# Expert and feed-forward layers: the second product moves 512 tokens, its input scaled on the way, and the experts are summed in one bank

## The chip, the cores and the metric

The kernel runs on the eight NeuronCores of one Trainium2 chip, the same program on every core. A core has five engines that run apart and meet at semaphores: TensorE (PE in the profile, its weight loads apart as PEld), VectorE (DVE), ScalarE (ACT), GpSimd (POOL) and SyncE (SP, which issues the DMAs here). The metric is the device time in microseconds (us) of the slowest core for one execution of the whole program.

## The reference

Four layers, each an attention part and a feed-forward part, are applied to 2 sequences of 1024 tokens of width 128, all in float32. Core k works on the sequence k // 4; the last layer is divided among the four cores of a sequence (256 tokens each). The change touches the feed-forward parts alone:

```
e1   out = sum over 8 experts of  cw[:, e] * (gelu(x @ w1[e].T) @ w2[e].T)            width 128, threshold router
f20  out = gelu(x @ w1 + b1) @ w2 + b2                                               width 512, no router
f21  the same with other weights
e3   y_e = gelu(x @ w_in[e] + b_in[e]) @ w_out[e] + b_out[e]; out = sum cw * y_e      width 128, best 2 of 8
e5   h = layernorm(x, ln_g[e], ln_b[e]); h = gelu(h @ w1[e] + b1[e])
     out = sum over e of  combine[..., e] * (h @ w2[e] + b2[e])                      width 512, best 2 of 8
e7   u = x @ W1[e] + b1[e]; act = u1 * sigmoid(u2); y = act @ W2[e] + b2[e]           width 256, best 1 of 8
```

`cw` is the weight of each expert for each token, zero for experts that the router did not choose. Every expert is computed for every token.

## The kernel before

The program is a row of stages; a stage is one block in which each engine has its own list of instructions, and the next stage starts when all engines have ended. The six stages e1, f20, f21, e3, e5 and e7 are calls of `moe_stage` (line 1856 on). Tokens lie in tiles of 128. A group is 512 tokens (TG = 4 tiles, NG = 2 groups), in e7 256 tokens (2 tiles, 1 group). The stage goes through units: group by group, and in each group expert by expert (16 units in e1, e3, e5, 2 in f20 and f21, 8 in e7).

A unit has three steps. `first` (L1917): for each of nf blocks of 128 hidden features, one matmul with w1 as the stationary operand and 512 tokens as the moving one, into banks 0 to 3. ScalarE evacuates each with its activation into `hid` (L1977; in e7 sigmoid L1973, and VectorE multiplies, L2006). `second` (L1932): for each tile of 128 tokens and each of no blocks, one matmul with 128 tokens of `hid` stationary and w2 (128 columns) moving, so the result in bank 4 or 5 has tokens on its partitions. `add` (L2020): VectorE multiplies each tile of the bank by the token's expert weight, a number per partition, and adds it to the stream, 4 instructions of 128x128 a unit (unweighted, one of 128x512, L2016).

TensorE's order is first(e), then second(e-1). In e1 all 16 `first` lie ahead, inside the router's search. The bias b2 of the weighted stages is one matmul a group (L1955), whose operands are the turned expert weights (L1951, copied by L2039) and b2 spread out by GpSimd (L1983); VectorE adds it to the stream (L2046). In f20 and f21 a matmul with one row (L1928) puts b2 into the bank. In e5 VectorE applies ln_g and ln_b for each expert (L1996, `shift`). ScalarE gives the first 4 permits for banks with an increment of a semaphore (L1963) that stands behind the router's exponential in its list.

One float32 matmul has two MATMUL and two LDWEIGHTS records in the trace: the 480 matmuls of L1932 are 960 records.

Of the kernel before, what the change touches and what calls it, by code (L numbers as in the profile page):

```python
# [13 lines left out]
ALU = mybir.AluOpType  # L14
# [15 lines left out]
NE = 8  # L30
# [1827 lines left out]
def moe_stage(c, name, src_t, w, dst, nf, func, experts=NE, weighted=True, gated=False, affine=False, load=None, router=None):  # L1858

# [8 lines left out]
    bank_of = lambda i: c.bank(i)[:, 0:W]  # L1868
    no = nf // 2 if gated else nf
    cv = c.carver  # L1870
    mark = cv.at
    early = router is not None and router["kind"] == "threshold"
    hid = cv.take(NG * experts if early else 2, no, W)
    sig = cv.take(2, W) if gated else None
    inp = cv.take(2, W) if affine else None
# [4 lines left out]
    bufs = 2 if experts > 1 else 1  # L1880
    shared = "b2" in w and weighted
    BIAS_AT = 2
    own = "b2" in w and not weighted
    if shared:
        cw_rows, b2_rows = cv.take(P)[0:NT * NE, :], cv.take(NT, P)[0:NT * NE]
    names = "input hidden read_act read_dve summed added cw_turned cw_copied b2_spread b2_summed b2_added"
    with c.stage(name, names + (" " + ROUTER_NAMES if router else "")) as (block, sems):
        s_in, s_h, s_ra, s_rd, s_y, s_add, s_ct, s_cc, s_bs, s_by, s_ba = sems[0:11]
        route_pool, route_tensor, route_scalar, route_vector = router_programs(c, sems[11:], **{"src_t": src_t, **router}) if router else [lambda eng: None] * 4
        s_cw = sems[-1]  # L1890
        unit = lambda g, e: g * experts + e
        slot = lambda g, e: unit(g, e) if early else e % 2
# [7 lines left out]
        @block.tensor  # L1900
        def _(pe):
            pe.sem_inc(s_h, 2 * nf)
            pe.sem_inc(s_y, bufs)

            def first(g, e):
                u = unit(g, e)
                src = src_t[:, bass.ds(g * W, W)]
                if affine:
                    pe.wait_ge(s_in, u + 1)
                    src = inp[:, e % 2, :]  # L1910
                for q, f in enumerate(order):

                    if gated:
                        pe.wait_ge(s_rd if q % 2 else s_ra, 2 * u + q // 2 + 1)
                    else:
                        pe.wait_ge(s_ra, u * nf + q + 1)
                    nc.tensor.matmul(bank_of((e * nf + q) % 4), w1(e, f), src, start=True, stop=True).then_inc(s_h, 1)  # L1917

            def second(g, e):
                u = unit(g, e)  # L1920
                pe.wait_ge(s_add, u + 1)
                if gated:
# [12 lines left out]

            if early:
                for e in range(experts):
                    first(0, e)
                route_tensor(pe, lambda k: first(1, k) if k < experts else None)
                pe.wait_ge(s_cw, 1)  # L1940
            else:
                route_tensor(pe)
            for g in range(NG):
                for e in range(experts + 1):
                    if e < experts and not early:
                        first(g, e)
                    if e == BIAS_AT and shared:
                        if g == 0:
                            if router:
                                pe.wait_ge(s_cw, 1)  # L1950
                            nc.tensor.transpose(c.bank(7)[0:NT * NE, 0:P], c.cw_flat[:, 0:NT * NE], c.ident[:]).then_inc(s_ct, 1)  # L1951
                        pe.wait_ge(s_cc, 1)
                        pe.wait_ge(s_bs, 1)
                        pe.wait_ge(s_ba, g + 1)
                        nc.tensor.matmul(bank_of(6), cw_rows, b2_rows.rearrange("p a b -> p (a b)")[:, bass.ds(g * W, W)],  # L1955
                                         start=True, stop=True).then_inc(s_by, 1)
                    if e >= 1:
                        second(g, e - 1)

        @block.scalar  # L1960
        def _(act):
            route_scalar(act)
            act.sem_inc(s_ra, 2 if gated else 4)  # L1963
            for g in range(NG):
                for e in range(experts):
                    u = unit(g, e)
                    for q, f in enumerate(order):
                        if gated and q % 2:
                            continue
                        act.wait_ge(s_h, 2 * nf + u * nf + q + 1)  # L1970
                        if gated:
                            act.wait_ge(s_rd, 2 * u + q // 2 + 1)
                            nc.scalar.activation(sig[:, q // 2, :], bank_of((e * nf + q) % 4), ACT.Sigmoid, bias=b1(e, f)).then_inc(s_ra, 1)  # L1973
                        else:
                            if not early:
                                act.wait_ge(s_y, u + 1)
                            nc.scalar.activation(hid[:, slot(g, e), f, :], bank_of((e * nf + q) % 4), func, bias=b1(e, f)).then_inc(s_ra, 1)  # L1977

        @block.gpsimd
        def _(pool):  # L1980
            route_pool(pool)
            if shared:
                nc.gpsimd.tensor_tensor(b2_rows, w["b2"][0:NT * NE].unsqueeze(1).to_broadcast([NT * NE, NT, P]),  # L1983
                                        c.own_tile[0:NT * NE, 0:NT].unsqueeze(2).to_broadcast([NT * NE, NT, P]), ALU.mult).then_inc(s_bs, 1)

        @block.vector
        def _(dve):
            dve.sem_inc(s_add, bufs)
            if shared:
                dve.sem_inc(s_ba, 1)  # L1990
            if gated:
                dve.sem_inc(s_rd, 2)

            def shift(g, e):
                dve.wait_ge(s_h, (unit(g, e) + 1) * nf)
                nc.vector.tensor_scalar(inp[:, e % 2, :], src_t[:, bass.ds(g * W, W)], w["ln_g"][:, e:e + 1],  # L1996
                                        w["ln_b"][:, e:e + 1], ALU.mult, ALU.add).then_inc(s_in, 1)

            def gate_up(g, e):
                u = unit(g, e)  # L2000
                for q in (1, 3):
                    f = order[q]
                    dve.wait_ge(s_h, 2 * nf + u * nf + q + 1)
                    dve.wait_ge(s_ra, 2 + 2 * u + q // 2 + 1)
                    dve.wait_ge(s_y, u + 1)
                    nc.vector.scalar_tensor_tensor(out=hid[:, slot(g, e), f, :], in0=bank_of((e * nf + q) % 4), scalar=b1(e, f),  # L2006
                                                   in1=sig[:, q // 2, :], op0=ALU.add, op1=ALU.mult).then_inc(s_rd, 1)

            def add(g, e):
                u = unit(g, e)  # L2010
                dve.wait_ge(s_y, u + 1 + bufs)
                dve.wait_ge(s_add, u + bufs)
                bank = bank_of(4 + e % 2)
                if not weighted:
                    d = flat(dst)[:, bass.ds(g * W, W)]
                    nc.vector.tensor_tensor(d, d, bank, ALU.add).then_inc(s_add, 1)  # L2016
                    return
# [5 lines left out]
                ins.then_inc(s_add, 1)  # L2023

            if affine:
                for e in range(2):
                    shift(0, e)
            if router:
                route_vector(dve)
                dve.wait_ge(s_cw, 1)  # L2030
# [456 lines left out]
```

## Time and profile before

| | |
|---|---|
| time, median of 3 runs | 1610.94 us (1603.5 to 1615.26) |
| span of the profiled execution (slowest core, 4) | 1606.1 us |
| the eight cores in it | 1593.2 to 1606.1 us |
| PE, DVE, ACT, POOL busy | 74%, 60%, 36%, 20% of the span |
| the six stages of `moe_stage`, first L1917 or L1932 to last add | 251.2 us in all |

A busy share is the mean over stages with different limits, so it says nothing about these six: each is to be read from its own stretch. The time by the clock between the starts of two records is what counts; the duration of a matmul record contains its way through the array and overlaps its neighbours. PEclk is the granted clock of TensorE, 1.00 at 2.4 GHz and 0.50 at 1.2 GHz.

### The profile page before, as it was taken

Reading aid. Unit: us, or ns where it says so; the run is one execution under the profiler, and the core shown is the slowest. Engines: PE = TensorE matmul, PEld = TensorE weight load, DVE = VectorE, ACT = ScalarE, POOL = GpSimd, SP = SyncE. Lnnn points to the kernel's source line nnn. Section 1 sums busy time; section 2 is a strip of 40 time slices with the busy share of each in tenths; the row PEclk is TensorE's granted clock in tenths of the full one; section 3 lists DMA queues with packets and bytes.
Section 4 is the critical chain, followed back from the end, with each engine's and each line's share of the span. In section 5 each row is a group of like instructions: output and inputs, shape, how many; then the busy total and the mean of one; then the engine's idle time right before and its main releaser. Section 6 shows DMA issues by size and latency. Waiting matters only on the chain. (4 is left out here: it accounts for less than half of the span.)

```text
span 1606.1 us, 15850 instructions; the slowest of 8 cores (1593.2 to 1606.1 us)
## 1 busy us (share of the span) xinstructions
PE 1194.6 (74%) x5499; PEld 612.8 (38%) x5499; DVE 959.1 (60%) x1807; ACT 571.9 (36%) x855; POOL 317.0 (20%) x172
## 2 busy tenths in 40 slices
PE   5936566666557768687784999689946999668997
PEld 2312222222224546455541344356732343332346
DVE  2379999999986764263465777242247674335304
ACT  2873333333313021322321355543330456411233
POOL 0135666566620034043002000000010000000000
PEclk9966877977876686787785699989975799755557
DMA  3000000000002000000125010000053000012000
GB/s 103 1 0 0 0 0 0 0 0 0 0 32 98 1 29 1 1 1 1 37 111 126 2 31 2 8 1 1 1 182 78 15 18 2 3 40 60 1 1 4
DMA packets 11854, 39.77 MB, mean 25 GB/s; under 512 B 3774, under 2 KB 8254, under 8 KB 9438
## 3 DMA queue, kind: packets, MB, share of 16 engines
q1 hardware_dynamic: 11774, 38.76, 8.2%
q8 instruction: 44, 0.72, 0.2%
q14 instruction: 36, 0.29, 0.1%
HBM read 34.02 MB, written 4.26 MB: 24 GB/s over the span
## 5 line engine op out<-in xcount | busy, mean ns | idle before, releaser
L324 PE MATMUL psum<-products,constants 128*128 128x512 f32 x256 | 187.8, 876 | 131.1 <-DVE products L526 131.1
L521 DVE TENSOR_TENSOR_SCAN scratch<-scratch 128x1024 f32<-128x1024 f32 x64 | 278.7, 4355 | 2.5 <-POOL scratch L470 2.5
L1222 DVE TENSOR_REDUCE small<-psum 128x1 f32<-128x512 f32 (+3 forms) x384 | 193.9, 553 | 95.9 <-PE psum L1110 64.5
L470 POOL TENSOR_TENSOR scratch<-scratch,normed 128x1024 f32<-128x1024 f32 x64 | 212.9, 3327 | 150.1 <-DVE scratch L521 144.1
L443 ACT ACTIVATE scratch<-weights,small 128x1024 f32<-128x1024 f32 x64 | 73.6, 1149 | 216.9 <-DVE scratch L521 216.9
L324 PEld LDWEIGHTS psum<-products,constants 128*128 128x128 f32 x256 | 60.9, 262 | 222.3 <-DVE products L526 171.8
L1932 PEld LDWEIGHTS psum<-weights,scratch 128*128 128x128 f32 x960 | 118.8, 199 | 23.8 <-issue 17.2
L1932 PE MATMUL psum<-weights,scratch 128*128 128x128 f32 x960 | 123.8, 285 | 1.5 <-DVE expert_weights L1853 0.5
L2020 DVE SCALAR_TENSOR_TENSOR x_stream<-psum,expert_weights,x_stream 128x128 f32<-128x128 f32 x192 | 54.1, 344 | 98.1 <-PE psum L1932 86.5
L1110 PE MATMUL psum<-weights 72*128 72x512 bf16 (+3 forms) x192 | 70.3, 424 | 50.1 <-DMA weights<-q_parts 45.1
L1977 ACT ACTIVATE scratch<-psum,weights 128x512 f32<-128x512 f32 x96 | 66.0, 687 | 107.4 <-PE psum L1917 107.4
L1168 ACT ACTIVATE scratch<-psum 128x1024 f32<-128x1024 f32 (+1 forms) x64 | 56.0, 916 | 115.3 <-PE psum L1092 115.3
L1917 PE MATMUL psum<-scratch,weights 128*128 128x512 f32 (+1 forms) x192 | 77.3, 552 | 3.9 <-ACTq L1963 2.2
L526 DVE TENSOR_TENSOR products<-scratch,normed_again 128x1024 f32<-128x1024 f32 x64 | 78.4, 1225 | 2.2
L637 POOL TENSOR_TENSOR scratch<-products 128x512 f32<-128x512 f32 (+1 forms) x11 | 13.4, 1218 | 303.0 <-DVE products L627 175.5
L1110 PE MATMUL psum<-scratch 72*128 72x512 bf16 (+3 forms) x192 | 68.0, 388 | 4.5 <-DVE scratch L1202 2.1
L1917 PE MATMUL psum<-normed_t,weights 128*128 128x512 f32 x96 | 62.1, 775 | 6.6 <-ACTq L1963 6.6
L1113 PE MATMUL psum<-constants_bf 128*128 128x128 bf16 x256 | 63.9, 252 | 0.0
L306 PE MATMUL psum<-scratch,part_rows_bf 96*128 96x512 bf16 x128 | 46.5, 449 | 21.5 <-ACT normed L433 16.9
L1090 PE MATMUL psum<-weights 75*128 75x512 bf16 (+3 forms) x192 | 55.1, 370 | 9.7 <-issue 3.5
L1457 DVE TENSOR_REDUCE small<-psum 128x1 f32<-128x512 f32 x48 | 32.3, 689 | 48.1 <-PE psum L1384 24.8
L1110 PEld LDWEIGHTS psum<-weights 72*128 72x128 bf16 x192 | 20.4, 110 | 92.6 <-DMA weights<-q_parts 45.5
(352 smaller groups left out, 1969.9 us busy)
## 6 DMA issues: line engine op xcount, KB each, us to landing
weights<-in_retention SPq DMA_DIRECT2D x1, 5068.5 KB, 16.9
weights<-in_gated_layer SPq DMA_DIRECT2D x1, 5036.5 KB, 16.9
weights<-k_parts SPq DMA_DIRECT2D x24, 192.0 KB
weights<-in_wide_experts SPq DMA_DIRECT2D x1, 4193.0 KB, 14.6
k_parts<-scratch SPq DMA_DIRECT2D x18, 128.0 KB, 2.4
weights<-q_parts SPq DMA_DIRECT2D x12, 192.0 KB
scratch<-k_parts SPq DMA_DIRECT2D x12, 192.0 KB
scratch<-q_parts SPq DMA_DIRECT2D x12, 192.0 KB
```

Source lines behind the costliest of these rows:

```text
L324: ins = nc.tensor.matmul(c.bank(SUM_BANK + GB * k + g), c.ident, read[:, unit % 2, g * GRP:(g + 1) * GRP], start=False, stop=n == NSTATE - 1)
L443: nc.scalar.activation(decay[:, unit % 2, :], delta[b][:, k, :], ACT.Exp, scale=neg_a[:, k, n:n + 1]).then_inc(s_dec, 1)
L470: nc.gpsimd.tensor_tensor(inp[:, unit % 2, :], du[b][:, k, :], b_all[:, turn % 2, :], ALU.mult).then_inc(s_inp, 1)
L521: nc.vector.tensor_tensor_scan(state[:, unit % 2, :], decay[:, unit % 2, :], inp[:, unit % 2, :], 0.0, ALU.mult, ALU.add).then_inc(s_st, 1)
L526: nc.vector.tensor_tensor(read[:, unit % 2, :], state[:, unit % 2, :], c_all[:, turn % 2, :], ALU.mult).then_inc(s_rd, 1)
L1110: ins = nc.tensor.matmul(bank[:, 0:hi - lo], q_buf[r][0:PROD_ROWS, h * SEQ + i * P:h * SEQ + n], k_buf[r][0:PROD_ROWS, h * SEQ + lo:h * SE ...
L1113: ins = nc.tensor.matmul(bank[:, hi - lo - P:hi - lo], c.ident_bf, mask, start=False, stop=True, skip_group_check=True)
L1168: nc.scalar.activation(dst[:, h % 2, 0:w], banks.rearrange("p a b -> p (a b)")[:, 0:w], ACT.Exp, scale=SCORE_SCALE).then_inc(s_exp, 1)
L1222: nc.vector.tensor_reduce(dst, bank[:, 0:hi - lo], AX.X, ALU.max, negate=True).then_inc(s_max, 1)
L1917: nc.tensor.matmul(bank_of((e * nf + q) % 4), w1(e, f), src, start=True, stop=True).then_inc(s_h, 1)
L1932: ins = nc.tensor.matmul(bank[:, t * P:(t + 1) * P], hid[:, slot(g, e), f, t * P:(t + 1) * P], w2(e, f), start=(f == 0 and not own), stop= ...
L1977: nc.scalar.activation(hid[:, slot(g, e), f, :], bank_of((e * nf + q) % 4), func, bias=b1(e, f)).then_inc(s_ra, 1)
```

## The change

`second` now holds w2 stationary and moves 512 tokens of `hid` (one matmul a block instead of four), so its result has features on the partitions. All 8 experts of a group accumulate in one bank (6 or 7). Since a token's weight is then no longer a number per partition, it is spread over the partitions: the expert weights are turned once (`turn_weights`, 8 transposes and 2 copies to `cw_t`, 8 x 512 each), and for each unit a matmul of 8 rows by 512 tokens (`spread`) fills bank 4 or 5 with expert e's weight on every partition; VectorE multiplies `hid` by that bank in place (`scale`, no blocks a unit). At the end of a group ScalarE copies the bank out (`copy_sum`), TensorE turns it (`turn_sum`, 4 transposes) and VectorE adds it once to the stream. The last group does this in two halves. b2 is a matmul of 8 rows into the same bank. The units issued ahead are 8 in e3, 3 in e5 and 1 in f20, f21 and e7; the e5 `shift` goes to GpSimd; the first four matmuls wait for no permit.

```diff
         @block.tensor
         def _(pe):
...
-                pe.wait_ge(s_add, u + 1)
-                if gated:
-                    pe.wait_ge(s_rd, 2 + 2 * (u + 1))
-                else:
-                    pe.wait_ge(s_ra, 4 + (u + 1) * nf)
-                bank = bank_of(4 + e % 2)
-                if own:
-                    nc.tensor.matmul(bank, c.ident[0:1, 0:1].to_broadcast([1, P]),
-                                     w["b2"].unsqueeze(1).to_broadcast([1, TG, P]), start=True, stop=False, skip_group_check=True)
-                for t in range(TG):
-                    for f in range(no):
-                        ins = nc.tensor.matmul(bank[:, t * P:(t + 1) * P], hid[:, slot(g, e), f, t * P:(t + 1) * P], w2(e, f),
-                                               start=(f == 0 and not own), stop=(f == no - 1), skip_group_check=own)
+            def spread(u):
+                g, e = divmod(u, experts)
+                pe.wait_ge(s_wc, max(g + 1, min(NG, u + 1)))
+                if u >= 2:
+                    pe.wait_ge(s_sc, (u - 1) * no)
+                nc.tensor.matmul(bank_of(SPREAD_AT + u % 2), c.ident[0:NE, e:e + 1].to_broadcast([NE, P]), cw_t[:, g * W:(g + 1) * W],
+                                 start=True, stop=True).then_inc(s_spr, 1)
+
+            def second(u):
+                g, e = divmod(u, experts)
+                bank = bank_of(SUM_AT + g)
...
+                for f in range(no):
+                    if weighted:
+                        pe.wait_ge(s_sc, u * no + f + 1)
+                    else:
+                        pe.wait_ge(s_ra, u * nf + f + 1)
+                    ins = nc.tensor.matmul(bank, w2(e, f), hid[:, u % HELD, f, :], start=e == 0 and f == 0 and not biased,
+                                           stop=e == experts - 1 and f == no - 1)
                 ins.then_inc(s_y, 1)
...
+            for u in range(UNITS):
+                if weighted and u + 1 < UNITS:
+                    spread(u + 1)
+                if not early and u + AHEAD < UNITS:
+                    first(u + AHEAD)
+                second(u)
+                for g in range(NG - 1):
+                    if u == last_of(g) + 1:
+                        turn_sum(g)
+            turn_sum(NG - 1)
...
         @block.vector
         def _(dve):
...
-                for t in range(TG):
-                    d = flat(dst)[:, bass.ds(g * W + t * P, P)]
-                    ins = nc.vector.scalar_tensor_tensor(out=d, in0=bank[:, t * P:(t + 1) * P],
-                                                         scalar=c.cw_flat[:, bass.ds(g * TG * NE + t * NE + e, 1)], in1=d,
-                                                         op0=ALU.mult, op1=ALU.add)
+                    h = hid[:, u % HELD, f, :]
+                    nc.vector.tensor_tensor(h, h, bank_of(SPREAD_AT + u % 2), ALU.mult).then_inc(s_sc, 1)
```

TensorE's list in e3 before, at the stage's start. L1917 is `first`, L1932 `second`, L1951 and L1955 the bias; a float32 matmul stands once here.

```order
-L1917 MATMUL psum<-normed_t,weights 128x512 x2
-L1932 MATMUL psum<-weights,scratch 128x128 x4
-L1917 MATMUL psum<-normed_t,weights 128x512
-L1951 MATMUL psum<-constants,expert_weights 64x128
-L1955 MATMUL psum<-scratch 128x512
-L1932 MATMUL psum<-weights,scratch 128x128 x4
-L1917 MATMUL psum<-normed_t,weights 128x512
```

A unit is one `first` and four short matmuls of `second`. The next piece is TensorE in e1 behind the router (all `first` are done): the removed row, and the start of what stands there now. L1918 is `turn_weights`, L1926 `spread`, L1942 `second`.

```order
-L1932 MATMUL psum<-weights,scratch 128x128 x64
+L1918 MATMUL psum<-constants,expert_weights 8x128 x8
+L1926 MATMUL psum<-scratch,constants 128x512 x2
+L1942 MATMUL psum<-scratch,weights 128x512
+L1926 MATMUL psum<-scratch,constants 128x512
+L1942 MATMUL psum<-scratch,weights 128x512
```

64 matmuls of 128 columns became 16 of 512, and 16 further ones of 512 columns (`spread`) stand between them, one ahead of each. VectorE in e1, behind the same router; L2025 copies the turned weights, L2046 is `scale`, L2052 the add to the stream.

```order
-L2020 SCALAR_TENSOR_TENSOR x_stream<-psum,expert_weights,x_stream 128x128 x64
+L2025 COPY scratch<-psum 8x512 x2
+L2046 TENSOR_TENSOR scratch<-scratch,psum 128x512 x10
+L2052 TENSOR_TENSOR x_stream<-x_stream,psum 128x512
+L2046 TENSOR_TENSOR scratch<-scratch,psum 128x512 x6
+L2052 TENSOR_TENSOR x_stream<-x_stream,psum 128x256 x2
```

The 64 short instructions behind `second` became 16 long ones ahead of it, and three adds.

## Rows read from the trace of the kernel before

**Rows 1.** Busy time by stretch: e1, f20, f21, e3, e5, e7.

```profile
core 4: us, PE busy (x) PEld busy (x) DVE busy (x) ACT busy (x) POOL busy (x), PEclk, DMA share, GB/s
544.30:566.30 22.00, 19.58 (x128) 16.88 (x128) 18.02 (x64) 0.00 (x0) 0.00 (x0) 0.93 0.00 1
655.60:678.90 23.30, 20.65 (x84) 13.10 (x84) 1.37 (x2) 6.78 (x9) 0.00 (x0) 0.83 0.00 1
754.30:777.70 23.40, 20.80 (x84) 13.25 (x84) 1.38 (x2) 6.78 (x9) 0.00 (x0) 0.82 0.00 1
789.20:824.70 35.50, 33.56 (x165) 21.82 (x165) 23.92 (x76) 12.53 (x18) 0.00 (x0) 0.94 0.01 1
1055.10:1175.90 120.80, 117.40 (x645) 82.97 (x645) 31.01 (x93) 45.45 (x66) 0.00 (x0) 0.98 0.00 1
1576.10:1602.30 26.20, 25.10 (x131) 21.72 (x131) 15.19 (x43) 9.38 (x19) 0.00 (x0) 0.89 0.00 1
```

**Rows 2.** Timeline (start, duration, engine, line), one unit of e3.

```profile
798.48 1.05 PE L1932 MATMUL psum<-weights,scratch 128*128 128x128 f32 x8
...
799.37 1.02 PE L1917 MATMUL psum<-normed_t,weights 128*128 128x512 f32 x2
...
800.23 1.05 PE L1932 MATMUL psum<-weights,scratch 128*128 128x128 f32 x8
```

**Rows 3.** Timeline, e1 behind the router.

```profile
544.35 4.33 PEld L1932 LDWEIGHTS psum<-weights,scratch 128*128 128x128 f32 x24 [0.75 <-DVE expert_weights L1853]
...
561.39 0.97 PEld L1932 LDWEIGHTS psum<-weights,scratch 128*128 128x128 f32 x8 [0.26 <-DVE x_stream L2020]
562.62 0.97 PEld L1932 LDWEIGHTS psum<-weights,scratch 128*128 128x128 f32 x8 [0.26 <-DVE x_stream L2020]
```

**Rows 4.** Timeline, TensorE in the first layer: a matmul of 8 rows.

```profile
47.13 3.70 PE L291 MATMUL psum<-scratch,weights 8*128 8x512 f32 x8
50.75 13.98 PE L274 MATMUL psum<-normed_t,scratch 128*128 128x512 f32 x32
```

**Rows 5.** Timeline, TensorE in e5 around the bias matmul of 64 rows.

```profile
1127.62 3.60 PE L1917 MATMUL psum<-scratch,weights 128*128 128x512 f32 x8
...
1131.15 1.12 PE L1955 MATMUL psum<-scratch 64*128 64x512 f32 x2
...
1132.20 3.84 PE L1932 MATMUL psum<-weights,scratch 128*128 128x128 f32 x32
...
1135.88 3.60 PE L1917 MATMUL psum<-scratch,weights 128*128 128x512 f32 x8
```

**Rows 6.** Timelines: single instructions near to the new ones.

```profile
799.05 0.69 DVE L2046 TENSOR_TENSOR x_stream<-x_stream,psum 128x512 f32<-128x512 f32 x1
...
1589.77 0.41 DVE L2046 TENSOR_TENSOR scratch<-scratch,psum 128x256 f32<-128x256 f32 x1
...
505.33 0.29 DVE L1819 COPY scratch<-psum 128x128 f32<-128x128 f32 x1 [0.43 <-PE psum L1759]
...
1049.40 1.19 POOL L1748 TENSOR_SCALAR scratch<-normed_t,weights 128x1024 f32<-128x1024 f32 x1 [112.77 <-POOLq L68]
...
1573.32 0.47 ACT L190 ACTIVATE scratch<-psum,weights 128x256 f32<-128x256 f32 x1 [0.57 <-PE psum L169]
```

**Rows 7.** Timeline, TensorE at the start of e5 and of e3.

```profile
1055.21 9.21 PE L1917 MATMUL psum<-scratch,weights 128*128 128x512 f32 x16 [0.98 <-ACTq L1963]
...
1064.26 3.73 PE L1932 MATMUL psum<-weights,scratch 128*128 128x128 f32 x32
...
789.29 2.93 PE L1917 MATMUL psum<-normed_t,weights 128*128 128x512 f32 x3 [2.36 <-ACTq L1963]
```

**Rows 8.** Timeline, TensorE in f20.

```profile
662.41 1.09 PE L1928 MATMUL psum<-weights,constants 1*128 1x512 f32 x2 [0.87 <-ACT scratch L1977]
...
663.44 3.84 PE L1932 MATMUL psum<-weights,scratch 128*128 128x128 f32 x32
...
671.58 1.09 PE L1928 MATMUL psum<-weights,constants 1*128 1x512 f32 x2 [0.87 <-ACT scratch L1977]
...
672.60 5.47 PE L1932 MATMUL psum<-weights,scratch 128*128 128x128 f32 x32
```

More of the change, by code:

```diff
@@ L1879, in moe_stage @@
     order = [2, 0, 3, 1] if gated else list(range(nf))
[L1880 to L1886, printed above, removed]
+    biased = "b2" in w
+    last_of = lambda g: (g + 1) * experts - 1
+    parts_of = lambda g: [(0, TG)] if g + 1 < NG else [(0, TG // 2), (TG // 2, TG)]
+    copies_before = lambda g: sum(len(parts_of(x)) for x in range(g))
+    turned_bank = lambda g, i: c.bank(SPREAD_AT + i if g + 1 == NG else SUM_AT + g)
+    names = "input hidden read_act read_dve spread scaled summed weights_turned weights_copied sum_copied sum_turned added"
     with c.stage(name, names + (" " + ROUTER_NAMES if router else "")) as (block, sems):
-        s_in, s_h, s_ra, s_rd, s_y, s_add, s_ct, s_cc, s_bs, s_by, s_ba = sems[0:11]
-        route_pool, route_tensor, route_scalar, route_vector = router_programs(c, sems[11:], **{"src_t": src_t, **router}) if router else [lambda eng: None] * 4
+        s_in, s_h, s_ra, s_rd, s_spr, s_sc, s_y, s_wt, s_wc, s_sumc, s_sumt, s_add = sems[0:12]
+        route_pool, route_tensor, route_scalar, route_vector = router_programs(c, sems[12:], **{"src_t": src_t, **router}) if router else [lambda eng: None] * 4
         s_cw = sems[-1]
-        unit = lambda g, e: g * experts + e
-        slot = lambda g, e: unit(g, e) if early else e % 2
         @block.sync
@@ new lines, in first, with turn_weights @@
+                    if gated and u:
+                        pe.wait_ge(s_rd if q % 2 else s_ra, 2 * (u - 1) + q // 2 + 1)
+                    elif m >= 4:
+                        pe.wait_ge(s_ra, m - 3)
+                    nc.tensor.matmul(bank_of(m % 4), w1(e, f), src, start=True, stop=True).then_inc(s_h, 1)
+            def turn_weights(g):
+                for t in range(TG):
+                    at = (g * TG + t) * NE
+                    ins = nc.tensor.transpose(c.bank(SPREAD_AT + g)[0:NE, t * P:(t + 1) * P], c.cw_flat[:, at:at + NE], c.ident[:])
+                ins.then_inc(s_wt, 1)
@@ L1940, in _ @@
-                pe.wait_ge(s_cw, 1)
+                    first(e)
+                route_tensor(pe, lambda k: first(experts + k) if k < experts else None)
             else:
                 route_tensor(pe)
[L1943 to L1958, printed above, removed]
+                for u in range(AHEAD):
+                    first(u)
@@ new lines, in _ @@
+            if weighted:
+                if router:
+                    pe.wait_ge(s_cw, 1)
+                for g in range(NG):
+                    turn_weights(g)
+                spread(0)
+            for u in range(UNITS):
[7 more added lines that the diff above has]
+                        turn_sum(g)
@@ L1962, in _, with evacuate, copy_sum @@
             route_scalar(act)
[L1963 to L1977, printed above, removed]
+            def evacuate(u):
+                g, e = divmod(u, experts)
+                for q, f in enumerate(order):
+                    if gated and q % 2:
+                        continue
+                    act.wait_ge(s_h, u * nf + q + 1)
+                    if gated:
+                        if u:
+                            act.wait_ge(s_rd, 2 * (u - 1) + q // 2 + 1)
+                        nc.scalar.activation(sig[:, q // 2, :], bank_of((u * nf + q) % 4), ACT.Sigmoid, bias=b1(e, f)).then_inc(s_ra, 1)
+                    else:
+                        if u >= HELD:
+                            act.wait_ge(s_y, u - HELD + 1)
+                        nc.scalar.activation(hid[:, u % HELD, f, :], bank_of((u * nf + q) % 4), func, bias=b1(e, f)).then_inc(s_ra, 1)
+            def copy_sum(g):
+                act.wait_ge(s_y, last_of(g) + 1)
+                for lo, hi in parts_of(g):
+                    nc.scalar.activation(total[:, g, lo * P:hi * P], c.bank(SUM_AT + g)[:, lo * P:hi * P], ACT.Copy).then_inc(s_sumc, 1)
+            for u in range(UNITS):
+                evacuate(u)
+                for g in range(NG - 1):
+                    if not early and u == min(last_of(g) + AHEAD, UNITS - 1):
+                        copy_sum(g)
+            for g in range(0 if early else NG - 1, NG):
+                copy_sum(g)
         @block.gpsimd
@@ L2028, in _ @@
             if router:
                 route_vector(dve)
[L2030 to L2049 removed]
+            if weighted:
+                if router:
+                    dve.wait_ge(s_cw, 1)
+                for g in range(NG):
+                    copy_weights(g)
@@ L2050, in moe_stage @@
+            for u in range(UNITS):
+                if gated:
+                    gate_up(u)
+                if weighted:
+                    scale(u)
+                    for g in range(NG - 1):
+                        if u == last_of(g) + 2:
+                            add(g)
+            for g in range(0 if not weighted else NG - 1, NG):
+                add(g)
     cv.at = mark
```

119 lines of the change are left out of this document (53 added, 66 removed).

## The prediction

> **What bounds the kernel now.** I read first the busy times of the six stages. In all of them TensorE is busy 86 to 97% of the stretch (19.58 of 22.0 us in e1, 33.56 of 35.5 in e3, 117.40 of 120.8 in e5), and no other engine over 82% [rows 1]. A busy matmul row can hide waits, so I then took the timelines for start-to-start times. In e3 a unit takes 800.23 - 798.48 = 1.75 us, with nothing between: eight records of `second` last 799.37 - 798.48 = 0.89 us and two of `first` 0.86 us [rows 2]. So e3 and e5 are bound by TensorE's columns. In e1, where all `first` are done, a unit takes 562.62 - 561.39 = 1.23 us: 0.97 of TensorE and 0.26 waiting for VectorE's `add` [rows 3]. e1 is bound by VectorE, with 0.34 us of TensorE to spare (1.23 - 0.89). In f20 and f21 TensorE waits 0.87 us for ScalarE ahead of each bias matmul [rows 8], and in each of the six stages it starts at half clock.
>
> **What `second` gives back.** 480 matmuls of 128 columns become 120 times 512 columns. Four short ones take 0.89 us, one long one 0.86 [rows 2]: 0.03 x 120 = 3.6 us, no more. The number of columns is the same, and the short matmuls already run end to end at 0.111 us a record, their weight loads beneath them.
>
> **What `spread` costs.** It is 56 new matmuls, 48 of 512 columns and 8 of 256. The trace has a matmul of 8 rows and 512 columns: eight records from 47.13 to the next line's start at 50.75, 3.62 us or 0.43 a record beside a rest of 0.2 [rows 4]. Few rows save nothing: 0.86 us each, 0.43 in e7, 48 x 0.86 + 8 x 0.43 = 44.7 us in all.
>
> The rest of 0.2 is a second cost. In e5 a matmul of 64 rows stands among matmuls of 128. Eight records of `first` are 3.43 us, so the short-row matmul could start at 1131.05 and starts at 1131.15; from there to the next it is 1.05 us for 0.86 of columns; and the 32 records behind it take 3.68 where 32 x 0.111 = 3.57 is their time [rows 5]. The changeover costs 0.10 + 0.19 + 0.11 = 0.40 us. I charge this for each excursion to short rows: 15 in e1 (the first two spreads stand together), 16 in e3 and 17 in e5 with their biases, 7 in e7, 2 in each of f20 and f21 as before. The trace has no excursion every two microseconds; its bounds are nothing and 0.40. I take 0.40, since 8 rows and 64 rows show the same rest.
>
> Changing the tiling mode drains the array, says the Trainium skill (TensorEngine Tiling (Array Packing), Key Properties). By that rule every spread pays, the trace agrees with 0.40 us, and the sum stays as below; without it the sum would be 20 us lower.
>
> **What lies beside.** `scale` is a 128x512 instruction with a bank as operand, 0.69 us [rows 6], once a unit in e1 and e3 in place of four adds, four times in e5: 0.69 of 2.1 us of TensorE, 0.69 of 3.0, 2.8 of 8.1. It is hidden, since spread(u) is issued a whole `second` ahead of the one that needs it. If the cover went, e1 would pay 0.69 us plus two signals a unit. The `shift` on GpSimd is half of a 1.19 us instruction, three units ahead. Hidden too.
>
> **Heads and tails.** Behind the router come 4 transposes, a copy of 8x512 and only then spread(0). A copy of 128 columns takes 0.29 us [rows 6], four times that is above and 0.29 below; the 0.69 of a two-operand instruction of this width lies between, and I take it. In e1 with the slow clock: 0.9 + 0.2 + 0.69 + 0.1 = 1.9 us. In e3 and e5 the 8 transposes (0.9) and 0.55 of waiting, 1.45. The tail is a copy of 256 columns (at most 0.47), two transposes, an add of 256 columns (0.41), the second half behind it and three signals: 2.0 us where 1.3 is now. The `turn_sum` inside costs 4 x 0.11 = 0.45. The first eight matmuls of e5 take 1064.26 - 1055.21 = 9.05 us for 6.9 of columns [rows 7]: 2.2 for the slow clock at each stage's start, as now. e1's first 24 records take 4.33 us for 2.67 [rows 3], 1.7. The first matmuls no longer wait for ScalarE's permit: e3 starts 1.8 us and e5 0.9 sooner of their idle 2.36 and 0.98 [rows 7].
>
> **Sum by stage**, each against its stretch [rows 1]:
> - e1: 1.9 + spreads 13.8 + 15 x 0.40 + seconds 13.8 + 0.45 + 1.7 + 2.0 = 39.6; was 22.0: +17.6.
> - e3: -1.8 + `first` 13.8 + 2.2 + 1.45 + 13.8 + 16 x 0.40 + 13.8 + 2 biases 1.7 + 0.45 + 2.0 = 53.8; was 35.5: +18.3.
> - e5: -0.9 + 55.0 + 2.2 + 1.45 + 13.8 + 17 x 0.40 + 55.0 + 1.7 + 0.45 + 2.0 = 137.5; was 120.8: +16.7.
> - e7: 13.8 + 2.2 + head 1.6 + spreads 3.4 + 7 x 0.40 + 6.9 + 0.4 + tail 1.4 = 32.5; was 26.2: +6.3.
> - f20 and f21: 6.9 + 2.2 + biases 1.7 + 2 x 0.40 + 6.9 + tail 2.0 = 20.5 each; were 23.3 and 23.4: -5.7. Here the change helps: the other group's `first` fills the 0.87 us waits, and the drop of the clock that made one group's 32 records 5.47 us where the other's were 3.84 [rows 8] has no idle time ahead of it any more.
>
> Together +53.2 us: 1606.1 becomes 1659.3. The three runs of before have their median 4.8 us above that execution, so I forecast 1610.9 + 53.2 = 1664 us.
>
> **The rivals.**
> - *The changeovers hide.* The 0.40 was seen where loads and waits meet; in a steady alternation the loads might slip beneath. All 51 new ones (15 + 14 + 15 + 7, two of before taken off in e3 and e5) for nothing: 1664 - 20 = 1644. Against it: the rest behind 8 rows [rows 4] and each side of the 64 rows [rows 5].
> - *The clock falls more often.* Each head now has a wait between dense matmuls, and e7 alternates short work. A fall costs 5.47 - 3.84 = 1.6 us [rows 8]; five to nine more make +8 to +15: 1672 to 1679. For it: f20 fell with 0.87 us of idle time ahead. Against: e5 ran at 0.98 over 120 us [rows 1].
> - *Not slower: the weight loads were what `second` waited for.* Then 960 loads become 256, and with 0.11 us from load to matmul as the price (the last part of the 0.40) 704 x 0.11 = 77 us come back: 1664 - 77 = 1587. It decides as soon as more than 53 / 704 = 0.076 us of a load was exposed. Against: a record and its load together take 0.111 us, of which 128 columns are already 0.107 by the 0.43 for 512 [rows 2].
> The Trainium skill (TensorE: Matmul & The Clock Gate, What overlaps and what doesn't) lets a weight load overlap matmuls in flight only for another row group, which would leave these exposed and speak for 1587. The trace does not bear that out.
> - *No change: the spreads run beside the others*, since they fill 8 of 128 rows. Then 44.7 + 20.4 fall away: 1599. Against: the 8-row matmuls took their full 0.43 us [rows 4], and the rows they use are also used by `second`.
>
> **How the numbers follow.** The forecast has 0.72, with a range of its own of 1656 to 1672 (the three runs of before spread over 12 us, and the heads are estimates). Hidden changeovers 0.11, more clock falls 0.11, exposed loads 0.03, spreads beside 0.03. A range of 1648 to 1680 holds the forecast, the clock rival and part of the hidden changeovers, and leaves out less than 2 in 10. One per cent, 16 us, is about what a measurement of this kernel can tell from no change: faster 0.03 (the loads), same 0.03 (1599 is 0.7% below), slower 0.94.
>
> **What would show it.** In e3 and e5 of after, the records of `spread` start to start 0.43 us apart, and about 1.25 us from one spread's start to a start of `second` behind it plus 0.1 lost ahead. In e1 units of 2.1 us (now 1.23), VectorE idle two thirds. e3 units of 3.0 us for the first eight and 2.1 for the rest. e1 near 40 us, e3 54, e5 138, e7 32, f20 and f21 20 to 21 each. Units of e1 at 1.75 would mean hidden changeovers; a shorter e5 would mean that loads were exposed. Wrong altogether would be a VectorE that TensorE waits for in every unit, or a clock below 0.9 in e5.

## The result, and the profile after

| | before | after |
|---|---|---|
| time, median of 5 runs of each, in turn on one chip | 1615.26 us | 1734.36 us |
| after / before | | 1.066 [1.0567, 1.0752] |
| span of the profiled execution | 1606.1 us (core 4) | 1707.8 us (core 2) |
| the eight cores in it | 1593.2 to 1606.1 us | 1668.7 to 1707.8 us |
| PE busy | 1194.6 us (74%) | 1308.1 us (77%) |

Two of the five runs of the kernel after fell in the chip's slower state, which the ratio leaves out and the median does not. The change makes the kernel slower, as forecast, but by about 107 us (0.066 x 1615) where 53 were forecast.

In the kernel after, L1913 is `first`, L1918 `turn_weights`, L1926 `spread`, L1934 the weighted bias, L1942 `second`, L1950 `turn_sum`, L2046 `scale`, L2052 the add. These are the six stages, to set beside [rows 1]: busy time by stretch, core 2, in the order e1, f20, f21, e3, e5, e7, with the granted clock as the figure behind POOL.

```profile
core 2: us, PE busy (x) PEld busy (x) DVE busy (x) ACT busy (x) POOL busy (x), PEclk, DMA share, GB/s
546.70:614.90 68.20, 67.06 (x80) 18.61 (x80) 13.79 (x21) 1.26 (x3) 0.00 (x0) 0.51 0.00 0
693.80:714.80 21.00, 20.25 (x44) 8.28 (x44) 1.35 (x3) 8.04 (x12) 0.00 (x0) 0.87 0.00 1
789.30:810.30 21.00, 20.30 (x44) 8.28 (x44) 1.35 (x3) 8.00 (x12) 0.00 (x0) 0.87 0.00 0
819.80:878.80 59.00, 57.52 (x116) 19.69 (x116) 18.71 (x33) 15.07 (x22) 0.00 (x0) 0.89 0.00 0
1110.00:1277.00 167.00, 165.70 (x309) 63.95 (x309) 47.92 (x84) 46.79 (x69) 9.25 (x12) 0.80 0.00 0
1671.20:1704.00 32.80, 31.00 (x118) 21.55 (x118) 16.47 (x47) 10.70 (x21) 0.00 (x0) 0.94 0.00 1
```

The same stretch of e5 on core 4:

```profile
core 4: us, PE busy (x) PEld busy (x) DVE busy (x) ACT busy (x) POOL busy (x), PEclk, DMA share, GB/s
1120.30:1258.70 138.40, 136.93 (x309) 55.06 (x309) 47.98 (x84) 46.78 (x69) 9.28 (x12) 0.98 0.00 0
```

| us | before [rows 1] | forecast | after, core 2 | off |
|---|---|---|---|---|
| e1 | 22.0 | 39.6 | 68.2 | +28.6 |
| f20, f21 | 23.3, 23.4 | 20.5 each | 21.0 each | +1.0 |
| e3 | 35.5 | 53.8 | 59.0 | +5.2 |
| e5 | 120.8 | 137.5 | 167.0 (core 4: 138.4) | +29.5 (+0.9) |
| e7 | 26.2 | 32.5 | 32.8 | +0.3 |

In every stage TensorE is busy 94% of the time or more, so it bounds them all, as forecast. Core 2 does not stand for all: e7 takes 7 us more on core 6, at a clock of 0.75, and e1 and e5 differ by core as told below. What sets e1 and e5 apart is the clock: 0.51 where e1 had 0.93, and 0.80 where e5 had 0.98. The six stages together grew by 369.0 - 251.2 = 117.8 us and the span by 101.7. The other 16 us lie in stages that the change does not touch. Ten of them are in the one ahead of f20, which took 70 us on this core after (623.7 to 693.8) and 80.5 on core 4 before (575.1 to 655.6), but 70 on cores 0, 1 and 2 of before as well: it differs by core, not by kernel.

**e1.** TensorE behind the router, core 2, timeline (start, duration, engine, line):

```profile
554.32 2.07 PE L1926 MATMUL psum<-scratch,constants 8*128 8x512 f32 x2
556.32 2.08 PE L1942 MATMUL psum<-scratch,weights 128*128 128x512 f32 x2
558.32 2.07 PE L1926 MATMUL psum<-scratch,constants 8*128 8x512 f32 x2
...
607.25 2.07 PE L1926 MATMUL psum<-scratch,constants 8*128 8x512 f32 x2
```

A unit takes 558.32 - 554.32 = 4.00 us, at 554 as at 607. No idle time stands in the rows: TensorE has work all the time and still stays at 1.2 GHz. Core 5 of the same execution:

```profile
581.43 2.08 PE L1942 MATMUL psum<-scratch,weights 128*128 128x512 f32 x2
583.30 1.06 PE L1950 MATMUL psum<-constants,scratch 128*128 128x128 f32 x4
584.29 1.42 PE L1926 MATMUL psum<-scratch,constants 8*128 8x512 f32 x2
...
586.70 1.12 PE L1926 MATMUL psum<-scratch,constants 8*128 8x512 f32 x2
...
588.80 1.12 PE L1926 MATMUL psum<-scratch,constants 8*128 8x512 f32 x2
```

Here the clock rises at about 585, where `second` and the `turn_sum` of the first group stand in a row, both of full height, and from then on a unit takes 588.80 - 586.70 = 2.10 us. The forecast had 2.12 (0.86 + 0.40 + 0.86). So the three terms of this unit were right at full clock, and the unit ran at the other level. On no core does it rise before that place. It does there on cores 3, 5 and 6 for the rest of the stage, on 1 and 7 for two units, and on 0, 2 and 4 not at all. Core 1:

```profile
587.89 1.25 PE L1926 MATMUL psum<-scratch,constants 8*128 8x512 f32 x2
...
590.13 1.12 PE L1926 MATMUL psum<-scratch,constants 8*128 8x512 f32 x2
...
592.80 2.07 PE L1926 MATMUL psum<-scratch,constants 8*128 8x512 f32 x2
```

It is up at 588 and down again by 592.8, with no idle time between.

VectorE waits, as forecast; by line, core 2, 546 to 618 us (count, busy and mean; then idle time before):

```profile
L2046 DVE TENSOR_TENSOR scratch<-scratch,psum 128x512 f32<-128x512 f32 x16 | 11.0, 687 | 46.9 <-PE psum L1926 46.9
```

**e5.** The same unit on core 2 and then on core 4:

```profile
1148.88 1.33 PE L1926 MATMUL psum<-scratch,constants 8*128 8x512 f32 x2
1150.14 4.49 PE L1913 MATMUL psum<-scratch,weights 128*128 128x512 f32 x8
1154.46 4.38 PE L1942 MATMUL psum<-scratch,weights 128*128 128x512 f32 x8
1158.76 1.33 PE L1926 MATMUL psum<-scratch,constants 8*128 8x512 f32 x2
```

```profile
1153.12 1.12 PE L1926 MATMUL psum<-scratch,constants 8*128 8x512 f32 x2
1154.17 3.70 PE L1913 MATMUL psum<-scratch,weights 128*128 128x512 f32 x8
1157.71 3.60 PE L1942 MATMUL psum<-scratch,weights 128*128 128x512 f32 x8
1161.23 1.12 PE L1926 MATMUL psum<-scratch,constants 8*128 8x512 f32 x2
```

9.88 us against 8.11, where 8.14 was forecast. The ratio, 1.22, is close to that of the clocks, 1.00 / 0.81 = 1.23; from 1130 to 1190 us cores 0 to 3, 6 and 7 had 0.80 to 0.83 granted and cores 4 and 5 had 1.00:

```profile
core 3: us, PE busy (x) PEld busy (x) DVE busy (x) ACT busy (x) POOL busy (x), PEclk, DMA share, GB/s
1130.00:1190.00 60.00, 60.00 (x111) 23.07 (x110) 14.88 (x24) 17.14 (x25) 4.61 (x6) 0.81 0.00 1
...
core 5: us, PE busy (x) PEld busy (x) DVE busy (x) ACT busy (x) POOL busy (x), PEclk, DMA share, GB/s
1130.00:1190.00 60.00, 60.00 (x137) 23.96 (x136) 17.42 (x29) 19.86 (x29) 5.38 (x7) 1.00 0.00 0
```

Two things are then to be explained: why the clock of e1 stays down, and what brings the 0.81 into e5.

### The profile page after: what moved, and what is told of

The parts are those of the page before. It is cut to its first block and busy times, and to the rows that moved or that the text cites. A ratio compares the mean times of both kernels' runs of the same rounds, so it can differ in the third digit from the quotient of the medians.

```text
span 1707.8 us, 14624 instructions; the slowest of 8 cores (1668.7 to 1707.8 us)
## 1 busy us (share of the span) xinstructions
PE 1308.1 (77%) x4967; PEld 576.9 (34%) x4972; DVE 961.5 (56%) x1707; ACT 578.5 (34%) x872; POOL 324.8 (19%) x185
## 5 line engine op out<-in xcount | busy, mean ns | idle before, releaser
L2046 DVE TENSOR_TENSOR scratch<-scratch,psum 128x512 f32<-128x512 f32 (+1 forms) x112 | 67.5, 644 | 171.4 <-PE psum L1926 171.4
L1942 PE MATMUL psum<-scratch,weights 128*128 128x512 f32 (+1 forms) x256 | 145.7, 704 | 0.2 <-DVE scratch L2046 0.2
L1913 PE MATMUL psum<-scratch,weights 128*128 128x512 f32 (+1 forms) x192 | 91.2, 629 | 0.3 <-PEq L68 0.3
L1942 PEld LDWEIGHTS psum<-scratch,weights 128*128 128x128 f32 x256 | 54.0, 224 | 85.2 <-issue 77.9
L1926 PE MATMUL psum<-scratch,constants 8*128 8x512 f32 (+1 forms) x112 | 77.7, 787 | 1.3 <-DVE scratch L2025 1.3
L1913 PE MATMUL psum<-normed_t,weights 128*128 128x512 f32 x96 | 63.5, 803 | 2.8 <-PEq L68 2.8
```

The source lines that it names most:

```text
L1913: nc.tensor.matmul(bank_of(m % 4), w1(e, f), src, start=True, stop=True).then_inc(s_h, 1)
L1926: nc.tensor.matmul(bank_of(SPREAD_AT + u % 2), c.ident[0:NE, e:e + 1].to_broadcast([NE, P]), cw_t[:, g * W:(g + 1) * W], start=True, stop= ...
L1942: ins = nc.tensor.matmul(bank, w2(e, f), hid[:, u % HELD, f, :], start=e == 0 and f == 0 and not biased, stop=e == experts - 1 and f == no ...
L2046: nc.vector.tensor_tensor(h, h, bank_of(SPREAD_AT + u % 2), ALU.mult).then_inc(s_sc, 1)
```

## The experiments

The theory: each `spread` has few rows, so it costs a changeover going in and one coming out, and it is these changeovers, one per microsecond or two, that keep e1's clock at 1.2 GHz. The rivals: it is the few rows themselves (less work in the array); it is the added 512 columns, whatever their shape; the clock of e1 is chance; and the long `second` has a part in it.

**1. Spreads of 64 rows.** The turned weights get rows of zeros up to 64, filled by GpSimd (not shown), and `spread` takes all 64. The bias matmul (L1934) keeps its 8 rows in runs 1 to 3.

```diff
-    cw_t = cv.take(NG * W)[0:NE, :] if weighted else None
+    cw_t = cv.take(NG * W)[0:64, :] if weighted else None
...
-                nc.tensor.matmul(bank_of(SPREAD_AT + u % 2), c.ident[0:NE, e:e + 1].to_broadcast([NE, P]), cw_t[:, g * W:(g + 1) * W],
+                nc.tensor.matmul(bank_of(SPREAD_AT + u % 2), c.ident[0:64, e:e + 1].to_broadcast([64, P]), cw_t[:, g * W:(g + 1) * W],
```

> The changed kernel with the turned expert weights padded by zeros to 64 partitions, so that each spread uses 64 rows instead of 8. Same number of columns, and still a changeover to and from 128 rows (0.40 us in the trace of before). Theory A (in e1 the clock stays at 1.2 GHz because matmuls of 8 rows count for little in what the chip takes for activity): the clock rises within the first ten microseconds of e1, units of 2.1 us instead of 4.0, e1 near 40 us instead of 68. Rival B (it is the gaps of the changeovers or the slow start that keep it down): e1 stays at 0.5 and near 68 us. For e5 theory C (the 0.81 clock there comes from dense matmuls alone, whatever the spreads are): no change, 138 to 167 us by core.

Measured: 1696.43 us, ratio 1.0425 [1.0348, 1.0502]. e1, core 7:

```profile
556.70 2.07 PE L1926 MATMUL psum<-scratch,constants 64*128 64x512 f32 x2
...
560.71 2.07 PE L1926 MATMUL psum<-scratch,constants 64*128 64x512 f32 x2
```

Still 4.01 us a unit, although eight times as many rows are in use, and on all eight cores the clock stays at 1.2 GHz through the first group, as with 8 rows. So the small number of rows alone does not explain the cold start. The rows do count where the clock is already up. With 8 rows the clock falls near the end of e3 on all eight cores (shown further below); here it doesn't on any of them, with the same changeovers in units of the same 2.1 us. e3 on core 7:

```profile
877.13 1.12 PE L1926 MATMUL psum<-scratch,constants 64*128 64x512 f32 x2
...
879.24 1.12 PE L1926 MATMUL psum<-scratch,constants 64*128 64x512 f32 x2
```

In the second half of e1 it is the same: with 64 rows the clock came up at the `turn_sum` on five cores and stayed up on all five; with single spreads of 8 rows it came up on eleven of the cores of two executions (after and run 6) and fell again on six. e5 took 137.1 to 138.6 us here, with 0.97 or more of the clock granted on all eight cores.

**2. Spreads of 128 rows.** The same edit with 128 in place of 64.

> The changed kernel with the expert weights padded to 128 partitions: each spread is a matmul of 128 rows, of which 120 are zeros, and no changeover is left. If 0.40 us a changeover is right, a unit of e1 is 1.72 us, one of e3 2.58 and one of e5 7.73 at full clock (measured in the changed kernel 2.11, 2.97 and 8.12). Theory A: e1 rises to full clock and takes about 33 us. Rival B (gaps): the same outcome, so this run prices the changeovers and the 64-row run tells A from B. Theory C: e5 falls to 0.81 on most cores as in the changed kernel; e5 then 131 us at full clock and 160 at 0.81. Whole kernel 45 to 60 us below the changed one.

Measured: 1662.51 us, ratio 1.0141 [1.0073, 1.0208]. e1, core 4:

```profile
549.79 2.57 PE L1926 MATMUL psum<-scratch,constants 128*128 128x512 f32 x4
552.28 1.13 PE L1942 MATMUL psum<-scratch,weights 128*128 128x512 f32 x2
553.25 1.02 PE L1926 MATMUL psum<-scratch,constants 128*128 128x512 f32 x2
...
554.96 1.02 PE L1926 MATMUL psum<-scratch,constants 128*128 128x512 f32 x2
```

The same columns, and the clock is up at about 551, 1 us behind the first spread here, and within 5 us on every core. A unit takes 554.96 - 553.25 = 1.71 us, just its 2 x 0.86 of columns: no changeover, and no weight load exposed. e1 took about 32 us. The added columns do not hold the clock down in e1; what does went away between 64 and 128 rows, and the changeover went with it. (The Trainium skill, TensorE: Matmul & The Clock Gate, What overlaps and what doesn't, lets a load overlap a matmul only for another row group; these rows have full-height matmuls end to end with their loads beneath, so here the measurement decides against it.)

**3. Spreads of 72 rows,** to narrow the step down; 72 in place of 64.

> The changed kernel with the turned expert weights padded by zeros to 72 partitions: each spread uses 72 rows. With 64 rows the changeover stood and e1 stayed at half clock; with 128 rows both the changeover and the cold stretch went. Theory G (changeovers are what holds the clock down in e1): if 72 rows need no changeover, e1 has units of 1.71 us at full clock, about 33 us in all, although only 72 of 128 rows are used. Theory A (the number of rows holds it down): 72 rows are hardly more than 64, so e1 stays at half clock, 3.4 us a unit, near 60 us. e5 132 us at full clock if there is no changeover, 138 if there is.

Measured: 1660.6 us, ratio 1.0277 [1.0221, 1.0333]. e1 and e5, core 4:

```profile
555.11 1.57 PE L1942 MATMUL psum<-scratch,weights 128*128 128x512 f32 x2
556.52 1.02 PE L1926 MATMUL psum<-scratch,constants 72*128 72x512 f32 x2
...
1154.05 1.02 PE L1926 MATMUL psum<-scratch,constants 72*128 72x512 f32 x2
...
1161.78 1.02 PE L1926 MATMUL psum<-scratch,constants 72*128 72x512 f32 x2
```

Eight rows more than in run 1, and both effects are gone: the clock rises at about 556, 8 us behind the first spread and within 9 us on every core, and the unit of e5 is 1161.78 - 1154.05 = 7.73 us. The changeover is then 8.11 - 7.73 = 0.38 us, forecast 0.40. At half clock it is 4.00 - 4 x 0.86 = 0.56 us. The likely cause is a change of the array's tiling, which no run shows directly. The Trainium skill (TensorEngine Tiling (Array Packing), Tiling Modes) has modes of 32, 64 and 128 rows, and the trace agrees, with 72 rows like 128 and 64 like 8. Runs 2 and 3 have nearly the same stages (e1 32 and 35 us, e5 132 in both at full clock); their ratios differ because before took 1626.58 us in the runs shared with run 2, on another chip, and 1613.52 in those shared with run 3.

**4. Half as many changeovers in e1, nothing else.** Two spreads stand together, then two `second`.

```diff
...
+                elif u % 2 == 0:
+                    for v in (u + 1,) if u == 0 else ():
+                        spread(v)
+                second(u)
+                if early and u % 2 and u + 2 < UNITS:
                     spread(u + 1)
-                if not early and u + AHEAD < UNITS:
-                    first(u + AHEAD)
-                second(u)
+                    spread(u + 2)
```

> The changed kernel (8 rows in a spread) with e1's order alone changed: two spreads, then two seconds, so that e1 has half as many changeovers with the same matmuls. At 72 rows without changeovers e1 rose to full clock. If it is the share of time lost at changeovers that holds the clock down (0.6 us of each 4.0 us unit at half clock), halving it lets the clock rise in the first group: units of 1.9 us, e1 near 40 us. If any steady alternation of row sizes holds it down, e1 stays at half clock with 3.7 us a unit, near 60 us. e3, e5 and e7 as in the changed kernel at full clock (138 us in e5).

Measured: 1676.09 us, ratio 1.038 [1.0332, 1.0428]. Core 4:

```profile
576.15 2.27 PE L1926 MATMUL psum<-scratch,constants 8*128 8x512 f32 x4
...
580.70 1.98 PE L1926 MATMUL psum<-scratch,constants 8*128 8x512 f32 x4
...
584.52 1.98 PE L1926 MATMUL psum<-scratch,constants 8*128 8x512 f32 x4
```

The clock now rises inside the first group on all eight cores, at about 577 on this one, 30 us behind the first spread, and 8 us behind it on core 6. e1 took 38 to 49 us, against 56 to 68 with single spreads. Rows, columns and work are those of the changed kernel; the changeovers are halved, and with that the stretches of one height between them are doubled. With runs 1 to 3 this shows that the changeovers keep the clock of e1 down. Whether it is by the time lost at them (0.56 us of each 4.00) or by the short stretches between them, these runs don't tell apart.

**5. The changed kernel without the spreads.** Those of all units but the first two are left out, and `scale` multiplies by the weights of the first two experts, so the sum over experts is not the reference's.

```diff
+                if u >= 2:
+                    return
                 pe.wait_ge(s_wc, max(g + 1, min(NG, u + 1)))
-                if u >= 2:
-                    pe.wait_ge(s_sc, (u - 1) * no)
...
-                dve.wait_ge(s_spr, u + 1)
+                dve.wait_ge(s_spr, min(u + 1, 2))
```

> The changed kernel without the spreads of units 2 and on: banks 4 and 5 keep the weights of the first two experts, and scale reads those, so the experts' weights are left out of the computation from the third unit on. All else is as in the changed kernel. By the prices 0.86 + 0.40 us a spread, a unit at full clock is 6.87 us in e5 and 1.72 in e3. Theory A: e1 is warm, since only matmuls of 128 rows are left, and takes 0.86 us a unit or what VectorE allows (0.69), 20 us in all. Theory C: e5 falls to 0.81 as well, since what remains is dense work of 128 rows: 8.6 us a unit on the cores that fall. Rival F (the spreads bring on the 0.81): e5 stays at 1.00, near 118 us on every core.

Measured: 1613.49 us, ratio 0.9919 [0.9875, 0.9964]. Core 4, e1:

```profile
550.73 3.78 PE L1926 MATMUL psum<-scratch,constants 8*128 8x512 f32 x4
554.43 10.25 PE L1942 MATMUL psum<-scratch,weights 128*128 128x512 f32 x18
```

Nearly all that the change costs is in the spreads: without them the kernel as a whole is a little faster than before. Its stages are not all back at their old length, though. From TensorE's first matmul in the stage to its last, e1 takes 24 us where it took 21 before, e3 38.8 to 40.2 (34.1), e7 27.4 to 32.4 (24.2 to 25.7), and e5 119.5 to 122.4 (119.4 to 120.4). What is left in them is the turned weights, the first two spreads and the `turn_sum`. `second` in its long form shows no loss in e5, where it has most of its work. Counted in the same way on cores whose clock was at half for the same 5 us of e5, one of the 14 spreads left out costs (137.7 - 120.3) / 14 = 1.24 us with 8 rows (core 4 of after, core 1 here) and (132.2 - 120.3) / 14 = 0.85 with 72 (core 2 of run 3). Forecast were 1.26 and 0.86.

**6. The changed kernel again,** unedited.

> The changed kernel once more, unaltered, on this chip. Its e5 ran at 0.81 on six of eight cores in its profile, while the variants with 64 and 128 rows and without spreads were at full clock there on most or all cores. If the 0.81 belongs to the kernel: again 160 to 167 us in e5 on most cores. If it comes and goes: 138 us on most cores now, and the whole some 25 us shorter than 1734. e1 in either case 56 to 68 us.

Measured: 1714.59 us, ratio 1.059 [1.0504, 1.0675]. Here e5 ran at full clock on all eight cores; core 3, 1130 to 1190 us:

```profile
core 3: us, PE busy (x) PEld busy (x) DVE busy (x) ACT busy (x) POOL busy (x), PEclk, DMA share, GB/s
1130.00:1190.00 60.00, 60.00 (x136) 23.75 (x134) 18.02 (x29) 19.88 (x29) 5.37 (x7) 1.00 0.00 0
```

e1 was as cold as in the first execution: 0.50 from 552 to 580 us on all eight cores. So the slow e1 belongs to the kernel and the 0.81 in e5 does not come with every execution. Over all profiled executions it stood for 119 to 151 us of e5 on six cores of eight in the first of after, and for 61 us on two (cores 2 and 3) in run 2. On cores 4 to 7 of run 2 and cores 4 and 5 of runs 1 and 5 it stood for 5 to 7 us; in e5 of runs 3, 4 and 6 and of before, not at all. Outside e5 it came in stages that the change does not touch as well, on all cores of runs 1, 2 and 5 (15 us of the span and more), which were all taken on one chip, and on cores 6 and 7 of run 8.

**7. The new form for f20 and f21 alone.** These two stages have no spreads; the other four keep the old form.

```diff
-        moe_stage(c, f"f2{i}", c.ht, lw, c.x if i else c.a, 4, ACT.Gelu, experts=1, weighted=False)
+        moe_stage_summed(c, f"f2{i}", c.ht, lw, c.x if i else c.a, 4, ACT.Gelu, experts=1, weighted=False)
```

> The kernel before, with the new form in the two unweighted stages f20 and f21 only. The prices say that the new form costs where a spread is needed and gains where none is: 22.6 us of each stage's TensorE stretch became 20.3 in the changed kernel. Expected: 4 to 6 us below before, 0.3% (1% more where before has a fall of the clock in these stages). Rival: no difference that can be measured.

Measured: 1607.83 us, ratio 0.9961 [0.9938, 0.9984]: 6 us faster than before, and better than both kernels. The forecast for this part was -5.7. f20 takes 20.0 to 20.3 us from first to last matmul, against 22.4 to 22.7 before.

**8. That, and the first permits given ahead of the router's exponential, with the `shift` of e5 on GpSimd.**

```diff
-            route_scalar(act)
             act.sem_inc(s_ra, 2 if gated else 4)
+            route_scalar(act)
```

> As the kernel with the new form in f20 and f21 only, and in the four weighted stages, otherwise old, two parts of the change that need no spread: ScalarE gives the first permits ahead of the router's exponential, and the e5 shift runs on GpSimd. TensorE starts 1.8 us sooner in e3, 0.9 in e5, 1.2 in e7, and the wait of 1.67 us at the group change of e5 goes. Expected: a further 4 to 6 us, about 10 below before (0.6%). Rival: TensorE's earlier start is at half clock and is given back, under 3 us.

Measured: 1606.0 us, ratio 0.9961 [0.994, 0.9983]. Nothing beyond run 7 is to be seen; the 4 to 6 us more did not come, and the rival is the nearer one. In e3 the earlier start is given back in full:

```profile
783.75 3.75 PE L1917 MATMUL psum<-normed_t,weights 128*128 128x512 f32 x4 [0.60 <-ACTq L1962]
```

TensorE now waits 0.60 us there in place of 2.36, and from first to last matmul e3 takes 35.7 to 35.8 us on every core where it took 34.0 in run 7, at a mean clock of 0.93 against 0.95. e5 gained, 117.7 to 118.2 us against 119.0 to 120.3, and starts 0.97 us sooner; that is about 2 us, too little to be read from the whole kernel.

## Why the prediction was right, and where it was wrong

- **`second` gives back little** (-3.6 us): right in kind. In run 5, which has it nearly without spreads, no weighted stage is shorter than before; 3.6 us over the six stages is too little to be read from these runs.
- **A spread costs its columns and a changeover**: right at full clock. 2.10 us for a unit of e1 at full clock (forecast 2.12), 8.11 for one of e5 (8.14); in e3 of core 2 a unit of the first kind is 842.01 - 839.04 = 2.97 us (2.98):

```profile
839.04 1.12 PE L1926 MATMUL psum<-scratch,constants 8*128 8x512 f32 x2
...
842.01 1.12 PE L1926 MATMUL psum<-scratch,constants 8*128 8x512 f32 x2
```

- **`scale` and `shift` are hidden**: right. VectorE waits for L1926 before each `scale`. The `shift` on GpSimd is 0.77 us, not half of 1.19, and hidden all the same.
- **f20, f21 and e7**: right within 0.5 us each on core 2. On cores 3 and 6 of the same execution e7 took 5 and 7 us more, at a mean clock of 0.82 and 0.75 (core 2: 0.94). That is the rival that feared for e7's clock, though larger than its price of 1.6 us a fall.
- **e5 at 137.5**: right where the clock was full (138.4 on core 4). On six cores of the profiled execution it was not. The prediction's argument, "Against: e5 ran at 0.98 over 120 us", read one execution of the kernel before as if it bound the others. It had named "a clock below 0.9 in e5" as a sign of being wrong altogether; on six cores that sign came.
- **e1 at 39.6: this is the step that failed.** The sum charged 1.7 us for the slow clock, read from e1 of before, where it rises within 24 short records [rows 3]. The clock rival asked where idle time stands ahead of work, and priced it by falls: "A fall costs 5.47 - 3.84 = 1.6 us", five to nine of them. But in e1 the clock has nothing to fall from. It starts at 1.2 GHz and does not rise, for half the stage on three cores and for nearly all of it on the others. The price is that of every unit in it: 4.00 - 2.12 = 1.9 us, up to 16 times, 30 us at most and 28.6 measured. The prediction had taken the changeover for 0.40 us of time; that it also keeps the clock from rising was not among its rivals.
- **e3, 5.2 us over**: the first 16 records take 829.56 - 819.87 = 9.7 us (2.8 us of slow clock for the 2.2 charged), and the clock falls near the end of the row of spread and second, with no idle time ahead of it:

```profile
868.65 1.12 PE L1926 MATMUL psum<-scratch,constants 8*128 8x512 f32 x2
869.71 2.03 PE L1942 MATMUL psum<-scratch,weights 128*128 128x512 f32 x2
871.66 2.07 PE L1926 MATMUL psum<-scratch,constants 8*128 8x512 f32 x2
873.66 3.43 PE L1942 MATMUL psum<-scratch,weights 128*128 128x512 f32 x4
```

The last four matmuls take 7.4 us for about 4, some 3 us more. It is the same alternation as in e1, but the changeovers alone do not bring this fall about: it came on all eight cores in each of the three profiled executions with 8 rows (after, runs 4 and 6; e3 58.4 us on every core but one), and on none with 64 rows, where e3 took 55.3 us with as many changeovers. Why the rows count here and not in the cold start of e1 stays open.

Of the 54 us between the forecast's +53 and the measured +107, the size of e1 explains 28 to 29 on the slowest core of both profiled executions of this kernel, e3 at least another 5. What the rest is depends on the execution. In the first it is the clock of e5, 29.5 us on core 2, partly offset by the 16 us in untouched stages. In run 6 it is not: e5 was at full clock, and the slowest core, 6, still took 1706.9 us. There e3 took 61.5 us (58.4 on the others) and e7 37.2 (32.3 to 33.9 on six others), both with more of the stage at half clock, and the untouched stage between f20 and f21 85 us where core 2 of after took 75. What brings the 0.81 on stays open; no run here changes only the operand that `second` moves. The Trainium skill (TensorE: Matmul & The Clock Gate, Seeing it yourself) describes a peak-current limit that takes a whole die to 13/16 once three of its cores run dense matmuls; the granted 0.81 agrees with its size, but cores 4 and 5 stood at 1.00 beside cores 6 and 7 of their die at 0.83, and e5 of run 6 had the same matmuls with none of it.

The slowest core decides: core 5 of after, whose clock rose in e1 and was full in e5, has a span of 1668.7 us, 65 over its own 1603.5 of before. The forecast of 53 comes near to that core, which still lost some 16 us to the cold first half of e1; the time is core 2's.

Two readings in the prediction are slightly off and change nothing: TensorE's lowest share of a stretch in [rows 1] is 89% (19.58 of 22.0 and 20.65 of 23.3), not 86%, and 32 x 0.111 is 3.55, not 3.57.

## What to carry to other kernels

In these runs a matmul of 8 or 64 rows among matmuls of 128 costs its full columns, and 0.4 us for going in and out; padding its operand with zeros to 72 or 128 rows takes the 0.4 us away (0.85 for 1.24 us here) at no cost that shows. Before you price work added to TensorE, ask of each stage which level of the clock it starts at and whether the new row of instructions lets it rise, and price every unit at both levels: a stage of 20 us that never warms up can cost more than all the instructions added to it. And a form that loses in four stages can win in the two that do without its costly part, so try them apart.

## What was not expected of the hardware

- Gapless work need not raise TensorE's clock if single matmuls of 8 or 64 rows alternate with one of 128: 0.50 granted through the first group of e1 on all eight cores, and for 67 us of a busy engine on three of them, and full clock within 5 us with 128 rows and within 9 with 72.
- The step lies between 64 and 72 rows, for the changeover (0.38 us to nothing) and for the cold start of e1 alike.
- Where the clock is up, 8 and 64 rows differ: at the same changeovers it fell in e3 on all eight cores with 8 rows, and on none with 64.
- A changeover costs more at half clock: 0.56 us in place of 0.38.
- The granted clock of a dense stage can be 0.81 on some cores of a die and 1.00 on others in one execution, and 1.00 on all in the next of the same kernel.
